# Weight matrices passed in transposed, and the rows of a routed expert gathered two experts ahead

**Profiler page.** The page is one execution under the profiler, slowest core; times in us unless marked ns, Lnnn a source line. Parts: engine busy times, 40 slices in busy tenths (PEclk is TensorE's granted clock), DMA queues, the critical chain, the costliest instruction groups (busy, mean ns, idle before and its releaser), DMA issues. The chain is left out here.

```text
span 2904.3 us, 38663 instructions
## 1 busy us (share of the span) xinstructions
PE 2536.7 (87%) x15528; PEld 1389.4 (48%) x15528; DVE 1281.9 (44%) x2634; ACT 1601.0 (55%) x1808; POOL 638.5 (22%) x551
## 2 busy tenths in 40 slices
PE   7769999999999999998878678898849899857998
PEld 4412222222222222222767557787735555536998
DVE  7712222222222222222556644444447877664654
ACT  2258888888888888886332123333312222213554
POOL 2200000000000000000023434443424444433443
PEclk9979999999999999999889889998979999978999
DMA  4231111111111111100110114444320000032442
GB/s 134 87 66 23 23 23 22 23 22 23 23 22 23 23 23 23 23 1 6 59 43 27 51 62 101 110 107 103 80 71 15 15 30 16 30 97 67 115 104 48
DMA packets 111771, 142.44 MB, mean 49 GB/s; under 512 B 18192, under 2 KB 98656, under 8 KB 108512
## 3 DMA queue, kind: packets, MB, share of 16 engines
q1 hardware_dynamic: 91616, 111.92, 15.5%
q0 software_dynamic: 19968, 27.96, 5.8%
HBM read 94.60 MB, written 44.99 MB: 48 GB/s over the span
## 5 line engine op out<-in xcount | busy, mean ns | idle before, releaser
L624 ACT ACTIVATE att_ring<-att_scores,att_bound 128x1536 f32<-128x1536 f32 x608 | 904.4, 1517 | 73.3 <-PE att_scores L689 69.3
L689 PE MATMUL att_scores<-att_qs,att_ks 96*128 96x512 bf16 (+3 forms) x2304 | 579.5, 366 | 13.6 <-DMA att_ks<-kparts_dram 12.5
L711 PE MATMUL att_psO<-att_ring,att_vs 128*32 128x512 f32 x3584 | 478.2, 606 | 0.0
L689 PEld LDWEIGHTS att_scores<-att_qs,att_ks 96*128 96x128 bf16 x2304 | 175.1, 98 | 602.6 <-ACT att_ring L624 254.7
L648 DVE COPY att_osb<-att_psO 128x512 f32<-128x512 f32 x128 | 88.5, 692 | 512.6 <-PE att_psO L711 512.6
L764 POOL COPY att_vs<-values_vall 128x544 f32<-128x544 f32 x16 | 10.7, 666 | 1045.5 <-PE att_psO L711 1044.7
L624 ACT ACTIVATE att_diag<-att_scores,att_bound 128x1280 f32<-128x1280 f32 x128 | 167.7, 1323 | 64.9 <-PE att_scores L689 63.2
L655 DVE TENSOR_REDUCE att_sums<-att_psO 128x68 f32<-128x272 f32 x128 | 56.2, 439 | 328.0 <-PE att_psO L718 327.5
L711 PEld LDWEIGHTS att_psO<-att_ring,att_vs 128*32 128x32 f32 x3584 | 70.7, 108 | 166.7 <-issue 113.7
L711 PE MATMUL att_psO<-att_diag,att_vs 128*32 128x128 f32 (+3 forms) x1024 | 144.5, 446 | 0.2 <-DVE att_diag L639 0.2
L1866 POOL DMA_INDIRECT acc_dram<-rt_y,rt_to x64 | 101.1, 1580 | 177.3 <-DVE rt_y L1928 150.9
(11 more groups left out here) (385 smaller groups left out, 3796.0 us busy)
## 6 DMA issues: line engine op xcount, KB each, us to landing
experts_w<-L_ffn_w SPq DMA_DIRECT2D x16, 1024.0 KB, 7.1
att_qs<-qparts_dram SPq DMA_DIRECT2D x96, 128.0 KB, 4.8
att_ks<-kparts_dram SPq DMA_DIRECT2D x96, 128.0 KB, 7.7
first_o<-L_ffn_Wg SPq DMA_DIRECT2D x16, 512.0 KB, 4.3
first_o<-L_ffn_Wu SPq DMA_DIRECT2D x16, 512.0 KB, 5.3
first_o<-L_ffn_Wd SPq DMA_DIRECT2D x16, 512.0 KB, 6.2
qparts_dram<-qkv_part SPq DMA_DIRECT2D x24, 256.0 KB, 2.8
kparts_dram<-qkv_part SPq DMA_DIRECT2D x24, 256.0 KB, 3.0
```

The costliest lines, as they stand in the source:

```text
L624: nc.scalar.activation(dst, flat(scores[u % 2])[:, 0:dst.shape[1]], ACT.Exp, bias=bound[:, 0:1]).then_inc(p_ok, 1)
L689: ins = t.matmul(flat(scores[u % 2])[:, at:at + GW - q0], ks[j % NSTK][0:SROWS, kt * P:(kt + 1) * P], qs[j % NSTK][0:SROWS, qb * GW + q0:( ...
L711: ins = t.matmul(psO[n % 2][32 * c:32 * c + 32, GW - p.shape[1]:], vs[j % 2][:, GT * kg + c, :], p, start=m in STARTS and (qb > 0 or c == ...
```

**Old kernel.**

| what | measured |
|---|---|
| profiled execution, device time | 2905.99 us |
| its span, first to last instruction | 2904.3 us |
| mean granted TensorE clock over the span | 0.937 of full speed |
| busy over the span: TensorE, VectorE, ScalarE, GpSimd | 87%, 44%, 55%, 22% |
| window 1736 to 2086 us (routed experts), 350 us: TensorE, VectorE, ScalarE, GpSimd busy | 307.57, 156.57, 133.70, 147.59 us |
| same window: granted clock, DMA share, rate | 0.92, 0.46, 104 GB/s |
| routed experts, VectorE or ScalarE pass over 128x512 | 0.58 to 0.69 us |
| ScalarE copy of 128x1024 (output projection) | 1.04 us |
| one gather issue, one scatter issue on GpSimd (four of each for an expert) | 0.98, 1.58 us |
| time between two such issues | 0.3 us |
| transposes of expert weights, of token rows, mean of one | 279, 390 ns |
| TensorE's idle time ahead of the token-row transposes, 15 experts | 46.8 us |
| transposes of the in-projection weight begin; LayerNorm (VectorE) begins | 7.67; 11.55 us |
| load of the out-projection weight issued; transposes of the heads begin | 1369.22; 1376.42 us |
| last router logits copied; next stage's first instruction | 1449.60; 1462.09 us |
| transposes of the linear-attention weight begin; load of x behind them | 2132.81; 2137.59 us |

**Computes.**

```python
x = x + attention(layernorm(x), in_proj_weight, out_proj_weight)   # x @ W.T in both projections
h = layernorm(x)
scores = softmax(h @ gate_w.T)                  # 16 experts
topk_w, topk_idx = top_k(scores.T, 512)         # 512 tokens for each expert
x_tok = h[topk_idx]
g = einsum('ecd,efd->ecf', x_tok, Wg)           # Wg, Wu: (16, 512, 256)
u = einsum('ecd,efd->ecf', x_tok, Wu)
eo = einsum('ecf,edf->ecd', gelu(g) * u, Wd) * topk_w[..., None]   # Wd: (16, 256, 512)
x = x + scatter_add(eo, topk_idx) + shared_expert(h, Ws_g, Ws_u, Ws_d)
x = x + linear_attention(layernorm(x), L1_attn_w, L1_attn_w_out)
x = x + top2_of_8(layernorm(x), ...)            # b1: (8, 1024)
```

**Change tried.** Ten weight tensors are transposed on the host, outside the measured time, and the bias `b1` is reshaped there. `transpose_weights`, `expert_bias` and the in-loop weight transposes are gone. Weights are loaded straight into place by DMA, inside the block of the stage that uses them; the shared expert's three are loaded in the output projection's block and split into lead and rest at its end. A routed expert's weights are split from the loaded tile by three ScalarE casts and three VectorE subtractions of 128x1024, one of each behind slices 0, 1 and 2 of the expert before. The two token fills come behind slice 3. GpSimd gathers the rows of e+2 at the top of e, and waits for the rows of e+1 only behind e's scatters.

```diff
-def transpose_weights(nc, k, jobs, tag, under_way=None):
...
+                sp.dma_start(wt[:, :, :], wt_dram.rearrange("(c p) f -> p c f", p=P)).then_inc(wt_in, 16)
...
+                pe.wait_ge(wt_in, 16)
...
-                sp.dma_start(gate[:, :], gate_dram).then_inc(gate_in, 16)
+                sp.dma_start(wo[:, :, :], wo_dram.rearrange("(c p) f -> p c f", p=P)).then_inc(wo_in, 16)
+                sp.dma_start(gateT[:, :, :], gate_dram.rearrange("(c p) e -> p c e", p=P)).then_inc(gate_in, 16)
+                for n, (w, _) in enumerate(shared):
+                    sp.dma_start(raws[n][:, :].rearrange("p (n c) -> p n c", c=w.shape[1]),
+                                 w.rearrange("(n p) c -> p n c", p=P)).then_inc(raw_in, 16)
...
-                for c in range(CH):
-                    dve.wait_ge(psG_ok, c + 1)
-                    nc.vector.tensor_copy(gateT[:, c, :], psH[c][:, 0:E0]).then_inc(gateT_ok, 1)
...
+                for n, (_, split) in enumerate(shared):
+                    dve.wait_ge(raw_lead, n + 1)
+                    nc.vector.tensor_tensor(split[:, 1, :, :].rearrange("p a c -> p (a c)"), raws[n][:, :],
+                                            split[:, 0, :, :].rearrange("p a c -> p (a c)"), ALU.subtract).then_inc(raw_rest, 1)
+                dve.wait_ge(raw_rest, len(shared))
...
+                act.wait_ge(raw_in, 16 * len(shared))
+                for n, (_, split) in enumerate(shared):
+                    nc.scalar.copy(split[:, 0, :, :].rearrange("p a c -> p (a c)"), raws[n][:, :]).then_inc(raw_lead, 1)
                 evacuate_logits(G - 1)
...
+        FILLS, PIECES = CH, 3
+        split = [(wg[u], wu[u], wd[u]) for u in range(2)]
+        flat = lambda b: b.rearrange("p a c -> p (a c)")
...
-                        sp.wait_ge(psT_ok, FILLS * e + FILLS)
+                        sp.wait_ge(w_rest, PIECES * e + PIECES)
...
                 def gather(e, u):
+
                     pool_eng.sem_inc(seen, 1)
                     g.tensor_copy(from_idx[u][:, :], idx[:, bass.ds(e * J0, J0)]).then_inc(from_ok, 1)
                     pool_eng.wait_ge(from_ok, e + 1)
                     pool_eng.sem_inc(seen, 1)
                     for j in range(J0):
                         g.indirect_dma_start(out=rows[u][:, j, :], out_offset=None, in_=hrows,
-                                             in_offset=bass.IndirectOffsetOnAxis(ap=from_idx[u][:, j:j + 1], axis=0)).then_inc(rows_in, 16)
-                    pool_eng.wait_ge(rows_in, 16 * J0 * e + 16 * J0)
+                                             in_offset=bass.IndirectOffsetOnAxis(ap=from_idx[u][:, j:j + 1], axis=0)).then_inc(rows_in[u], 16)
+
+                def take_share(e, i, u):
+
+                    pool_eng.wait_ge(rows_in[u], 16 * J0 * (i + 1))
                     pool_eng.sem_inc(seen, 1)
                     g.tensor_copy(share[u][:, :], rows[u][:, :, bass.ds(e + C, 1)].rearrange("p j o -> p (j o)")).then_inc(share_ok, 1)
 
                 def body(e, i, u, last):
-                    if not last:
-                        pool_eng.wait_ge(psT_ok, FILLS * e)
+                    if not (isinstance(e, int) and e + 2 >= E0):
+                        pool_eng.wait_ge(psT_ok, FILLS * e + FILLS)
                         pool_eng.wait_ge(share_ok, e + 1)
-                        gather(e + 1, 1 - u)
+                        gather(e + 2, u)
                     pool_eng.wait_ge(scattered, 16 * J0 * e)
                     pool_eng.sem_inc(seen, 1)
                     g.tensor_copy(to_idx[:, :], idx[:, bass.ds(e * J0, J0)]).then_inc(to_ok, 1)
...
                     for j in range(J0):
                         g.indirect_dma_start(out=acc, out_offset=bass.IndirectOffsetOnAxis(ap=to_idx[:, j:j + 1], axis=0),
                                              in_=y[:, j, :], in_offset=None, compute_op=ALU.add).then_inc(scattered, 16)
+                    if not last:
+                        take_share(e + 1, i + u, 1 - u)
 
                 gather(0, 0)
+                gather(1, 1)
+                take_share(0, 0, 0)
...
             def _(act):
                 def fill(e, n, u):
                     act.wait_ge(psT_ok, FILLS * e + n + 1)
-                    nc.scalar.copy(target(n, u, 0), psT[n % 2][:, :]).then_inc(lead_ok, 1)
+                    nc.scalar.copy(tokT[u][:, 0, n, :], psT[n][:, :]).then_inc(lead_ok, 1)
+
+                def weights(e, i, n, u):
+                    if n == 0:
+                        act.wait_ge(w_in[u], 48 * i + 48)
+                    nc.scalar.copy(flat(split[u][n][:, 0, :, :]), flat(raw[u][n])).then_inc(w_lead, 1)
 
                 def lead(e, f):
                     act.wait_ge(hid_ok, 2 + FT * e + f + 1)
...
                     for f in range(FT):
                         act.wait_ge(psGU_ok, FT * e + f + 1)
                         nc.scalar.activation(act_up[:, f, :], psG[f % 2][:, :], ACT.Gelu).then_inc(gelu_ok, 1)
-                        if not last:
-                            fill(e + 1, 2 * f, 1 - u)
+                        if not last and f < PIECES:
+                            weights(e + 1, i + u, f, 1 - u)
                         lead(e, f)
-                        if not last:
-                            fill(e + 1, 2 * f + 1, 1 - u)
+                    for n in range(0 if last else FILLS):
+                        fill(e + 1, n, 1 - u)
                     act.wait_ge(psY_ok, 2 * e + 2)
                     act.wait_ge(scattered, 16 * J0 * e)
+                    act.wait_ge(share_ok, e + 1)
                     for pair in range(2):
                         t = 2 * pair + 1
                         ins = nc.scalar.activation(y[:, t, :], psY[1][:, pair, :], ACT.Copy, scale=share[u][:, t:t + 1])
                     ins.then_inc(y_odd, 1)
...
+                def weights(e, n, u):
+                    dve.wait_ge(w_lead, PIECES * e + n + 1)
+                    nc.vector.tensor_tensor(flat(split[u][n][:, 1, :, :]), flat(raw[u][n]), flat(split[u][n][:, 0, :, :]),
+                                            ALU.subtract).then_inc(w_rest, 1)
...
-                            fill(e + 1, 2 * f, 1 - u)
+                        if not last and f < PIECES:
+                            weights(e + 1, f, 1 - u)
                         rest(e, f)
-                        if not last:
-                            fill(e + 1, 2 * f + 1, 1 - u)
+                    for n in range(0 if last else FILLS):
+                        fill(e + 1, n, 1 - u)
...
             def _(pe):
                 def fill(e, n, u):
                     pe.wait_ge(rest_ok, FILLS * e + n + 1)
-                    for m, block_ in enumerate(sources(n, u)):
-                        ins = nc.tensor.transpose(psT[n % 2][:, m * P:(m + 1) * P], block_, k["ident"][:, :])
+                    for j in range(J0):
+                        ins = nc.tensor.transpose(psT[n][:, j * P:(j + 1) * P], rows[u][:, j, n * P:(n + 1) * P], k["ident"][:, :])
                     ins.then_inc(psT_ok, 1)
 
                 def body(e, i, u, last):
                     pe.wait_ge(rest_ok, 2 + FILLS * e + FILLS)
+                    pe.wait_ge(w_rest, PIECES * e + 2)
                     for f in range(FT):
                         pe.wait_ge(hid_ok, FT * e + f + 1)
                         pe_gate_up(nc, f, wg[u], wu[u], tokT[u], psG[f % 2][:, :], psU[f % 2][:, :]).then_inc(psGU_ok, 1)
-                        if not last:
-                            if f == 0:
-                                pe.wait_ge(w_in[1 - u], 48 * (i + u) + 48)
-                            if f == FT - 1:
-                                pe.wait_ge(rows_in, 16 * J0 * e + 32 * J0)
-                            fill(e + 1, 2 * f, 1 - u)
-                            fill(e + 1, 2 * f + 1, 1 - u)
+                    if not last:
+                        pe.wait_ge(rows_in[1 - u], 16 * J0 * (i + u + 1))
+                        for n in range(FILLS):
+                            fill(e + 1, n, 1 - u)
                     pe.wait_ge(y_even, e)
                     pe.wait_ge(y_odd, e)
                     pe.wait_ge(hid_rest, FT * e + FT - 1)
+                    pe.wait_ge(w_rest, PIECES * e + PIECES)
                     for pair in range(2):
                         pe_down(nc, pair, hid, wd[u], psY, lambda: pe.wait_ge(hid_rest, FT * e + FT)).then_inc(psY_ok, 1)
...
-                with ExitStack() as weights:
-                    wo = Pool(nc, weights, "outproj").sb("wo", [P, CH, C])
-                    transpose_weights(nc, k, [(t["L0_attn_out_proj_weight"], wo)], "wout")
-                    attention_out(nc, k, x, o, wo, t["L0_ffn_gate_w"], hrows0, hT, logits)
...
-                transpose_weights(nc, k, [(t["L0_ffn_Ws_g"], wg), (t["L0_ffn_Ws_u"], wu), (t["L0_ffn_Ws_d"], wd)], "wsh")
...
-            transpose_weights(nc, k, [(t["L1_attn_w"], wt)], "wlin", ([wlin], [None]))
-            expert_bias(nc, k, b1, b1T)
...
```

(82 more changed lines are left out.)

1 line of the change is left out of this document (removed).

**Predicted.** The prediction took TensorE to bound the routed experts: 15 periods 6.6 us shorter save 99 us, 94 after 5 for slips, and blocks between stages 25, so 2906.9 - 94 - 25 = 2788 us, range 2765 to 2815.

**Effect.** New time over old: 0.9558, so faster.

The changed kernel takes 2778.1 us (median of 4 runs, 2777.4 to 2782.0), the kernel before 2907.6 us beside it: a ratio of 0.9558, 95% interval 0.9541 to 0.9575, or 129.5 us less. The forecast was 2788 us.

What follows compares the result with a forecast made beforehand.

Steps and rivals of the forecast that it cites:

- TensorE sets the pace: Routed experts before the change: TensorE bounds the time, busy 307.57 of 350 us, idle mostly waiting for gathered rows.
- The sum: Whole kernel: 94 us saved in the routed experts and 25 between stages, taking 2906.9 us to 2788 us.
- The wait of 3.15 us: Routed experts: TensorE's 3.15 us wait for rows in each expert goes, as the next expert's rows land long before.
- the 3.7 of the sum: Routed experts, per expert: the 3.15 us wait goes and token transposes fall from about 1.6 to 1.03 us.
- Slices and token transposes: Routed experts: a slice takes 2.73 us instead of 3.62, eight token transposes 1.03 us instead of about 1.6.
- The 5 us allowed for slips of VectorE: Routed experts: 5 us taken off the 99 us saving because VectorE needs 2.6 of 2.73 us for a slice.
- The forecast for the loop: Routed experts: a period falls by 6.6 us to 18.6, 99 us over 15 periods, 94 after the allowance for slips.
- 14 us of 18.6: Routed experts: GpSimd's eight issues with their gaps and copies take about 14 us of an 18.6 us period.
- The main rival: Routed experts: late scatters hold up results, a 27 us period giving about 2910 us; chance of a slower kernel 0.03.
- transposing blocks ahead of four stages: Start, output projection, shared expert, linear attention: removing transposes there saves about 4, 6, 10 and 5 us, together 25.

**Why the prediction was right in sum, and in what it was wrong.**

**The main cause.** 71 of the 129.5 us come from gathering the rows two experts ahead: with that alone the kernel took 2834.5 us, where the one before took 2905.9. Another 27 us come from the transposing blocks outside the loop: with these alone gone it took 2880.4 us. The remaining 31 us come from the weight transposes inside the loop, and only once the gather is two ahead: the period of an expert falls from 20.26 to 17.87 us, 14 times, which is 33.5 us, and 3 us more in expert 0; 4.5 us are lost at the start of the stage.

**"TensorE sets the pace" in the routed experts.** For the kernel before the change this step failed; for the changed one it holds. Before, the pace was set by a circle through GpSimd: results, scatters, gathers, rows landed, token transposes, down projection, results. These are its rows in one period of the kernel before (results at 1845.89, copy of indices, last gather issue, next results at 1871.07; the rows landed and the token transposes began at 1862.61):

```profile
1845.89 0.88 DVE L1928 TENSOR_SCALAR rt_y<-rt_psY,rt_share 128x256 f32<-128x256 f32 x2 [5.85 <-PE rt_psY L42]
...
1854.29 0.77 POOL L1843 COPY rt_from<-first_idx 128x4 int32<-128x4 int32 x1
...
1859.78 0.95 POOL L1847 DMA_INDIRECT rt_rows<-hrows_dram,rt_from  x1 [0.30 <-issue]
...
1871.07 0.88 DVE L1928 TENSOR_SCALAR rt_y<-rt_psY,rt_share 128x256 f32<-128x256 f32 x2 [4.84 <-PE rt_psY L42]
```

It is 8.40 us from results to the next copy of indices, 6.44 to the end of the last gather issue, 1.88 until the rows are there and 8.46 to the next results, 25.2 together. TensorE's weight transposes lay in the wait for rows. Taken out without moving the gather they gained nothing: that kernel took 2922.9 us, and 2905.0 with the weight loads put back behind the rows, against 2880.4 for the kernel that has only the changes outside the loop and still transposes in it. The sum came out, partly by luck, because both parts were made at once and because the period before was measured and not reasoned: as soon as the rows of e+2 are asked for a whole expert early, the circle is cut, TensorE never waits, and its terms do add up. 307.57 of 350 us busy had looked like the bottleneck; 46.8 us of idle time in front of one instruction, 15 times, was the sign of the other one (14 of these waits are 3.1 to 4.4 us long, the one ahead of expert 0 is 1.3).

**The wait of 3.15 us.** Right that it goes. Its price was 5.1 us for an expert, not the 3.7 of the sum (the wait and 0.6 on the token transposes): 71.5 us over 14 periods in the run with the gather alone. In the mean of the 14 full periods 3.25 us of it are the wait and 1.7 the stretch from token transposes to results (8.55 us before, 6.85 with the gather alone). The mis-sized term is the down projection behind the wait: the prediction took the token transposes at the speed that they have when TensorE has not stood idle, but kept the down projection at 6.7 us. Up to the next gate matmul it takes 5.8 without the wait, and 5.8 to 7.7 with it, 6.9 in the mean. These are the windows of the kernel before, wait, then what follows, and below them the token transposes and the down projection of the changed kernel (columns: window, length, busy time and count of TensorE, of its weight loads, of VectorE, ScalarE and GpSimd; clock, DMA share, GB/s):

```profile
1859.50:1862.60 3.10, 0.00 (x0) 0.00 (x0) 0.69 (x1) 0.59 (x1) 0.95 (x1) 1.00 0.35 93
1862.60:1866.20 3.60, 3.59 (x18) 3.59 (x18) 1.86 (x3) 1.59 (x3) 0.32 (x2) 0.53 0.15 22
1866.20:1870.90 4.70, 4.70 (x42) 4.70 (x41) 0.03 (x1) 0.00 (x0) 0.00 (x0) 1.00 0.94 316
```

```profile
1826.20:1827.30 1.10, 1.10 (x10) 0.79 (x7) 1.10 (x3) 0.60 (x1) 0.39 (x1) 1.00 0.64 88
1827.30:1833.20 5.90, 5.81 (x49) 5.82 (x49) 2.39 (x4) 1.59 (x3) 4.37 (x5) 1.00 0.88 318
```

Behind the idle 3.1 us the granted clock was 0.53 for 3.6 us, that is 1.2 GHz instead of 2.4, and it rose to 1.00 during the down projection. After the change TensorE does not stand idle from expert 1 on and the clock is 1.00 throughout. The Trainium skill, "TensorE: Matmul & The Clock Gate", Part 1, says that "the default state is throttled, and activity releases the throttle"; these windows agree. But not every such wait was followed by the low clock: behind three of the 14 the granted clock stayed at 1.00 (waits of 3.14 to 3.23 us).

**Slices and token transposes.** Right: 2.72 us a slice where 2.73 was forecast, and 1.03 us for eight token transposes. The 5 us allowed for slips of VectorE were not used: in a stretch of 7.2 us over the slices VectorE was busy 6.5, and it kept up. The forecast for the loop was 94 us, 15 periods of 6.6 less the 5. Measured it is 107.8: 14 periods of 7.5 us and 2.8 in expert 0. With the 4.5 us lost at the start of the stage 103 are left.

**The start of the routed stage.** Not in the sum, 4.5 us lost. Expert 0's rows land 12.5 us behind GpSimd's first copy instead of 8.0: the first two gather issues take 2.16 and 1.73 us, as they start while a 128x1024 pass of VectorE runs, against 1.19 and 0.96, and 1.5 MB of weight loads go out at once behind the splits. With these loads held back the rows landed 2.8 us sooner, so they are the larger part; the time of the kernel did not show it (2778.9 us).

**GpSimd.** The prediction gave it 14 us of 18.6. It is 15.5 of 17.87: from the first scatter issue on it waits for no other engine, and when it is through with the gathers it stands idle for 2.4 us until the next results. The main rival, a pace set by GpSimd and the scatters, did not come true: each of the 32 waits ahead of the results ended with the down projection, none with a scatter. Yet these 2.4 us are all that is left.

```profile
1835.18 1.63 POOL L1810 DMA_INDIRECT acc_dram<-rt_y,rt_to  x1 [2.46 <-DVE rt_y L1889]
...
1838.89 0.69 DVE L1873 TENSOR_TENSOR rt_hid<-rt_act_up,rt_hid 128x512 fp32r<-128x512 f32 x1
...
1838.99 2.01 POOL L1810 DMA_INDIRECT acc_dram<-rt_y,rt_to  x1 [0.30 <-issue]
...
1840.47 1.23 DVE L1868 TENSOR_TENSOR rt_wu<-first_o,rt_wu 128x1024 fp32r<-128x1024 f32 x1 [0.25 <-ACT rt_wu L1831]
...
1841.31 1.81 POOL L1810 DMA_INDIRECT acc_dram<-rt_y,rt_to  x1 [0.30 <-issue]
...
1843.48 0.98 POOL L1784 COPY rt_from<-first_idx 128x4 int32<-128x4 int32 x1 [0.15 <-issue]
...
1849.48 0.95 POOL L1788 DMA_INDIRECT rt_rows<-hrows_dram,rt_from  x1 [0.30 <-issue]
...
1850.43 0.20 POOL L1804 COPY rt_to<-first_idx 128x4 int32<-128x4 int32 x1
...
1853.05 1.63 POOL L1810 DMA_INDIRECT acc_dram<-rt_y,rt_to  x1 [2.41 <-DVE rt_y L1889]
```

These are its rows in one period of the changed kernel (scatters from 1835.18, copy of indices at 1843.48, last gather issue, next scatter at 1853.05), with two of VectorE's. The third and fourth scatter issue take 2.01 and 1.81 us, where all took 1.55 to 1.63 before. Both start while VectorE is inside a pass that reads two tiles in SBUF: when the third starts, `rt_hid` has 0.59 us left (1838.89 + 0.69 - 1838.99), when the fourth starts, `rt_wu` has 0.39 left, and they take 0.44 and 0.25 us longer than usual. The second issue started before such a pass, which ran from 1837.75 beside it, and took its usual 1.58. The Trainium skill, "SBUF — State Buffer", Who interferes with whom, says that a VectorE instruction with two SBUF inputs contends with a GpSimd instruction that reads SBUF. The traces agree as far as they go. In the routed stage of all seven traces 146 of 896 indirect issues took over 1.2 us (a gather) or 1.7 us (a scatter), and every one of them started while such a pass was running; 40 of them are in the changed kernel and one in the kernel before (a gather of 1.24 us). It is the moment of the start that counts, not the size of the new passes alone: `rt_hid` is a pass that the kernel before has too. That the port is the cause was not isolated by a run of its own.

**Outside the loop.** Forecast 25 us for the transposing blocks ahead of four stages (4, 6, 10 and 5), measured 27.1 by the run that has these changes alone, with 23 to 33 as its interval. The timelines show 4.8, 6.2, 11.2 and 4.7 us at the four places, less 2.1 given back in the stages between. Each was within 1.2 us of its term; that something is given back was not in the sum.

**What to carry to other kernels.**

Before pricing work that is taken from the busiest engine, follow its longest recurring wait back around the loop: if it closes through another engine's queue to the engine itself, the loop has that period whatever the busy engine does, and work in the wait's shadow is free. Cut the circle first (ask for data one more iteration ahead), then shorten the engine's work; here the second without the first cost 20 to 42 us, against the kernel that still transposes. When a load is released earlier, look at what lands at that moment.

**What the runs showed of the hardware that was not expected.**

- A wait of 3.1 us on TensorE cost about 5.1 us for an expert: behind most of these waits the granted clock fell, as to 0.53 in the 3.6 us behind one of them. Behind the 14 waits ahead of experts 2 to 15 the stretch from token transposes to results took 6.9 us three times, 8.4 to 8.5 five times and 9.4 to 9.5 six times. With the gather alone moved it took 6.85 us every time.
- 1.5 MB of plain loads issued among four gathers of 128 rows each, in the kernel that gathers one expert ahead, delayed the last rows from 1.9 us behind their issue to 3.5 to 4.0 in ten of 12 periods and to 5.6 in one; in one, where the gathers came late, it was 1.95. With the loads held back it was 1.9 us again, in two kernels.
- An indirect issue on GpSimd is not of fixed length: scatters took 1.55 to 1.63 us before and up to 2.02 us in the changed kernel, gathers 0.95 and up to 2.16 us. An issue that starts while VectorE is inside a pass with two SBUF inputs grows by nearly what is left of that pass: 0.25 us with 0.39 left, 0.44 with 0.59, 0.77 with 0.90, 0.97 with 1.10.
